# Three stages of a deformable convolution in one block, with the next stage's first gathers issued early and one PSUM buffer less

## The chip, the cores and the metric

The kernel runs on one core of a Trainium2 chip. The metric is the device time of one execution in microseconds. Before the change three timed runs took 3559.53, 3540.35 and 3557.5 us (median 3557.5), and one further execution was profiled.

## The reference

The input is 8 images of 512 x 52 x 52 in float32. Two deformable convolutions follow each other, each with a batch norm and a leaky ReLU, and the input is added at the end.

```python
def _dcnv2(x, w_off, b_off, w, b, k, pad):
    om = conv(x, w_off, pad) + b_off           # offsets y, offsets x, mask for each of k*k taps
    oy, ox = om[:, :P], om[:, P:2 * P]
    mask = sigmoid(om[:, 2 * P:])
    val = _bilinear(x, oy + base_y, ox + base_x) * mask[:, None]   # four corners, weighted
    return einsum('ncphw,ocp->nohw', val, w) + b
def _bn_lrelu(x, g, b, m, v):
    y = (x - m) * (g / sqrt(v + EPS)) + b
    return where(y > 0, y, 0.1 * y)
h = _bn_lrelu(_dcnv2(x, w_off1, b_off1, w1, b1, 1, 0), g1, bb1, m1, v1)   # 512 -> 256 channels, 1 tap
h = _bn_lrelu(_dcnv2(h, w_off2, b_off2, w2, b2, 3, 1), g2, bb2, m2, v2)   # 256 -> 512 channels, 9 taps
return x + h
```

The offsets depend on the data, so every bilinear sample is a gather. Matrix products are made from three products each, of an upper and a lower half of both operands.

## The kernel before, in words

The 21632 pixels are cut into 169 tiles of 128 pixels, with a pixel on a partition. Three stages run one behind the other. Each is a block of its own, with five instruction programs (one for each engine) and a barrier at its end, and the second block reuses the memory of the first.

Stage one multiplies x by the first weights, before sampling, and writes the result to `table1` in DRAM. Rows of that table hold two neighbouring lines, so one gathered row pair gives all four corners of a sample. It runs in 13 chunks of 13 tiles. ACT makes the upper half of x (L344), DVE the lower (L450), PE multiplies (L326), ACT copies out (L352). DVE also computes where stage two samples (`sample_plan`, in two parts, at L180 to L202) and splits the second weights.

Stage two gathers a row of `table1` for each pixel (POOL, L603, eight slots), blends it (ACT scales the near columns into PSUM at L669, DVE adds the far columns at L771, then the lines at L784 and L792), applies the ReLU, writes `table2`, and computes the offsets of the second convolution with PE, ACT and DVE. Per chunk they end as a plan (weights and rows for nine taps), which SP writes to DRAM (L592). At its start DVE writes constants (L760 to L766).

Stage three is the second convolution. Four tiles make a super; there are 41 such supers and two smaller ones, and each has nine taps, 387 taps in all. A unit is one tile at one tap. For a unit POOL gathers a row (L1011, 18 slots), ACT scales the near columns in place (L1024), DVE adds the far ones (L1070), ACT scales the first line into `val` (L1031), DVE adds the second (L1077, semaphore `sampled`). These four operations run staggered by up to three units. For a tap PE transposes the units (L1129) into `psum_val`, ACT copies them as the upper half `val_hi` (L1037), DVE subtracts for the lower half `val_lo` (L1084), and PE multiplies (L1142, 24 matmuls of 512 columns). Behind the ninth tap ACT evacuates four blocks to `z_sb` (L1046), DVE applies the ReLU (L1091) and adds the residual (L1101), and SP stores.

The order on each engine is written out by hand in a function `step(it, r)` per engine. It is unrolled for the first 18 taps and for the last ones; between them a loop runs 18 taps (two supers) in a pass. In step r, PE transposes tap r and multiplies tap r-2; ACT makes the upper half of tap r-3 ahead of unit 1, DVE the lower half ahead of unit 2; evacuation, ReLU and residual stand in taps 4 and 5 of the next super. `psum_val` has two buffers, `val_hi` and `val_lo` three.

Of the kernel before, what the change touches and what calls it, by code (L numbers as in the profile page):

```python
# [8 lines left out]
C_MID = C_OUT // 2  # L9
# [18 lines left out]
VALS = 3  # L28
TABLE_ROWS = PIXELS + WIDTH
# [9 lines left out]
SLOTS = 8  # L39

# [24 lines left out]
def deformable_kernel(nc, x, w1, norm1, w_off2, w2, norm2, norm2_col, b_off1, b_off2, where, grid,  # L65
# [16 lines left out]
    with ExitStack() as ctx:  # L82
# [7 lines left out]
        early = ctx.enter_context(ExitStack())  # L90

        def early_sb(name, shape, dt=f32):
            return early.enter_context(nc.sbuf_tensor(name, shape, dt))

        w2_hi = sb("w2_hi", [P, SLABS, C_OUT], f32r)
        w2_lo = sb("w2_lo", [P, SLABS, C_OUT], f32r)
        val_hi = sb("val_hi", [P, VALS, KT2, BLOCK_PX], f32r)
        val_lo = sb("val_lo", [P, VALS, KT2, BLOCK_PX], f32r)
# [7 lines left out]
        plan_sb = early_sb("plan_sb", [P, CHUNK + 1, PLAN])  # L106
        area_a = early_sb("area_a", [P, KT1 * CHUNK_PX + KT1 * N1])
# [4 lines left out]
        Q_SIZE = P + CHUNK_PX + WIDTH  # L112
        area_b = early_sb("area_b", [P, SLOTS * 4 * C_MID + Q_SIZE])
# [13 lines left out]
        C_SIZE = 4265  # L127
        area_c = early_sb("area_c", [P, C_SIZE])
# [20 lines left out]
        fold = part(DY)[0:3 * DY + 1, :]  # L149
# [6 lines left out]
        psum_t = early.enter_context(nc.psum_tensor("psum_t", [P, 8 * 512], f32))  # L156

        gather_cleared = sem("gather_cleared")

# [53 lines left out]

        def table_writes(eng, table, source, c, half, written):
# [7 lines left out]

        with ExitStack() as phase:
            def sem(name):
                return phase.enter_context(nc.semaphore(name))

            y_stage = phase.enter_context(nc.sbuf_tensor("y_stage", [P, CHUNK, C_MID], f32))
            w1_hi = phase.enter_context(nc.sbuf_tensor("w1_hi", [P, KT1, N1], f32r))
            w1_lo = phase.enter_context(nc.sbuf_tensor("w1_lo", [P, KT1, N1], f32r))
# [8 lines left out]
            table_written = [sem("table_written_a"), sem("table_written_b")]  # L238
# [5 lines left out]
            w2_split = sem("w2_split")  # L244
            om_ready = sem("om_ready")
            gate_ready = sem("gate_ready")
            chain = sem("chain")
            setup = sem("setup")
            block = phase.enter_context(nc.Block())
# [18 lines left out]
            @block.sync  # L268
            def _(sp):
# [27 lines left out]
            @block.gpsimd  # L297
            def _(pool):
# [15 lines left out]
            @block.tensor  # L314
            def _(pe):
# [16 lines left out]
            @block.scalar  # L332
            def _(act):
# [13 lines left out]
                def copy_y(c, j):  # L347
                    for half, (j0, n) in enumerate(HALVES):
                        if j == j0:
                            act.wait_ge(table_written[half], (c + 1) * 32)  # L350
# [4 lines left out]
                    for half, (j0, n) in enumerate(HALVES):  # L355
                        if j == j0 + n - 1:
                            act.wait_ge(y_copied, c * CHUNK + 6 + j0 + n)
                            table_writes(act, table1, y_stage, c, half, table_written[half])
# [23 lines left out]
                for half in range(2):  # L382
                    act.sem_inc(table_written[half], 32)
                act.wait_ge(edge_written, 64)
                chunk(0, first=True)
                with act.Fori(1, CHUNKS - 1) as c:
                    chunk(c)
                chunk(CHUNKS - 1, last=True)
# [3 lines left out]
                for half in range(2):  # L392
                    act.wait_ge(table_written[half], (CHUNKS + 1) * 32)

            @block.vector
            def _(dve):
# [57 lines left out]
                def plan(nth):  # L454
# [4 lines left out]
                    def link_in_plan(ins):  # L459
                        steps[0] += 1  # L460
                        ins.then_inc(chain, 1)
                        dve.wait_ge(chain, nth * PLAN_STEPS_1 + steps[0])
# [18 lines left out]

                chunk(0, first=True, slabs=range(0, 4))
# [3 lines left out]
                with dve.Fori(4, CHUNKS - 1) as c:  # L486
                    chunk(c)
                chunk(CHUNKS - 1, last=True)
                plan(1)


        with ExitStack() as phase:
            def sem(name):
                return phase.enter_context(nc.semaphore(name))

# [696 lines left out]
```

## Time and profile before

| quantity | value |
|---|---|
| timed runs | 3540.35 to 3559.53 us, median 3557.5 |
| profiled execution | 3550.21 us |
| its span, first to last instruction | 3548.4 us |
| mean granted clock of TensorE | 0.934 |
| busy share of PE, DVE, ACT, POOL | 88%, 78%, 70%, 64% |
| instructions | 53440 |

The span is what lies between the first and the last instruction; the execution's own time has 1.8 us around it. Busy time counts instructions that compute or move data, not waits. Matmuls are pipelined, and their ends are modelled, so that a busy PE need not be at its peak; what says more is the distance of the same instruction from one tap to the next. Stage one lies at 0 to 308 us, stage two at 311 to 698 us, stage three from there to the end.

### The profile page before, as it was taken

The numbers are of one execution on the slowest core, as the hardware profiler recorded it, in microseconds if no ns is written. First come the engines' busy times: TensorE is split into PE (matmuls) and PEld (weight loads), VectorE is DVE, ScalarE is ACT, GpSimd is POOL, SyncE is SP. The second block draws the span as 40 slices with busy tenths as digits, with TensorE's granted clock in tenths as the row PEclk, the third lists the DMA queues.
The fourth block names the chain that finished last, engine by engine and source line by source line (L and its number), as shares of the span: only waits on it lengthen the run. The fifth ranks groups of instructions, "written<-read, shape, count | busy, mean of one in ns | idle before, by whom it ended". The sixth has DMA issues, their size and how long they took to land.

```text
span 3548.4 us, 53440 instructions
## 1 busy us (share of the span) xinstructions
PE 3136.2 (88%) x15660; PEld 2524.3 (71%) x15660; DVE 2776.5 (78%) x4851; ACT 2490.3 (70%) x4737; POOL 2268.0 (64%) x1701
## 2 busy tenths in 40 slices
PE   6996888669899898899899899889899889889889
PEld 6995444357777786677687677678678778768679
DVE  6546999678788787787787788779779778779777
ACT  4565777567777686677687677668668677668666
POOL 0002444277787787777687687787687778777674
PEclk9998999879999899999899999999899999899899
DMA  9998999898898899888998998998998988998885
GB/s 308 326 338 291 381 390 361 291 335 310 311 324 313 316 320 333 297 308 292 328 323 301 334 328 289 344 335 291 329 334 290 329 317 309 328 341 285 322 285 214
DMA packets 455983, 1126.69 MB, mean 318 GB/s; under 512 B 42716, under 2 KB 201564, under 8 KB 455696
## 3 DMA queue, kind: packets, MB, share of 16 engines
q0 software_dynamic: 244672, 891.09, 70.1%
q1 hardware_dynamic: 122960, 145.46, 12.1%
q10 hardware_dynamic: 88192, 88.61, 7.3%
q14 instruction: 131, 1.07, 0.1%
q8 instruction: 28, 0.46, 0.1%
HBM read 987.98 MB, written 137.04 MB: 317 GB/s over the span
## 4 chain that ended last, share of the span: by engine, by line
PE 62%; issue 9%; DVE 4%; another core or an unknown queue 2%; ACT 2%; DMA 1%; POOL 0%; DVEq 0%; ACTq 0%; POOLq 0%
PE psum_acc L1142 53%; PE psum_val L1129 9%; DVE gather L1070 2%; DMA gather<-table,plan_in 1%; DVE val L1077 1%; ACT gather L1024 1%; DVE val_lo L1084 1%; DVE z_sb L1091 0%; ACT val L1031 0%; ACT val_hi L1037 0%; DVE stage L1101 0%; POOL gather L1011 0%; ACT z_sb L1046 0%; DVEq L1068 0%
## 5 line engine op out<-in xcount | busy, mean ns | idle before, releaser
L1011 POOL DMA_INDIRECT gather<-table,plan_in x1521 | 2102.1, 1382 | 739.2 <-issue 434.6
L1070 DVE SCALAR_TENSOR_TENSOR gather<-gather,plan_in 128x512 f32<-128x512 f32 x1521 | 1134.3, 746 | 569.0 <-ACT gather L1024 423.0
L1142 PE MATMUL psum_acc<-val_hi,w_hi 128*128 128x512 f32 (+2 forms) x3096 | 1261.5, 407 | 95.4 <-issue 51.2
L1142 PE MATMUL psum_acc<-val_lo,w_hi 128*128 128x512 f32 (+2 forms) x3096 | 1228.7, 397 | 44.6 <-issue 43.6
L1142 PE MATMUL psum_acc<-val_hi,w_lo 128*128 128x512 f32 (+2 forms) x3096 | 1227.5, 396 | 37.6 <-issue 37.2
L1024 ACT ACTIVATE gather<-gather,plan_in 128x512 f32<-128x512 f32 x1521 | 1088.1, 715 | 186.7 <-DMA gather<-table,plan_in 136.1
L1031 ACT ACTIVATE val<-gather,plan_in 128x256 f32<-128x256 f32 x1521 | 761.2, 501 | 153.9 <-DVE gather L1070 141.0
L1142 PEld LDWEIGHTS psum_acc<-val_hi,w_hi 128*128 128x128 f32 x3096 | 599.5, 194 | 230.0 <-issue 74.9
L1077 DVE SCALAR_TENSOR_TENSOR val<-gather,plan_in,val 128x256 f32<-128x256 f32 x1521 | 727.7, 478 | 0.0
L1142 PEld LDWEIGHTS psum_acc<-val_lo,w_hi 128*128 128x128 f32 x3096 | 600.3, 194 | 171.5 <-issue 66.1
L1142 PEld LDWEIGHTS psum_acc<-val_hi,w_lo 128*128 128x128 f32 x3096 | 598.4, 193 | 173.2 <-issue 52.9
L1037 ACT ACTIVATE val_hi<-psum_val 128x1024 fp32r<-128x1024 f32 (+2 forms) x387 | 386.7, 999 | 298.3 <-remote 254.2
L1129 PE MATMUL psum_val<-ident,val 128*128 128x128 f32 x3042 | 419.7, 278 | 115.0 <-issue 109.6
L1129 PEld LDWEIGHTS psum_val<-ident,val 128*128 128x128 f32 x3042 | 363.6, 143 | 179.3 <-issue 133.5
L1084 DVE TENSOR_TENSOR val_lo<-psum_val,val_hi 128x1024 fp32r<-128x1024 f32 (+2 forms) x387 | 463.9, 1199 | 5.0 <-ACT val_hi L1037 4.8
L603 POOL DMA_INDIRECT area_b<-table,area_c x169 | 161.0, 953 | 441.3 <-issue 306.7
L631 PE MATMUL psum_t<-area_a,area_c 128*96 128x408 f32 (+1 forms) x624 | 247.7, 521 | 0.0
L326 PE MATMUL psum_t<-w_hi,val_hi 128*128 128x260 f32 x676 | 199.7, 295 | 40.4 <-DVE val_lo L450 39.7
L1046 ACT ACTIVATE z_sb<-psum_acc,bias 128x512 f32<-128x512 f32 (+2 forms) x172 | 116.4, 677 | 157.8 <-remote 85.3
L450 DVE TENSOR_TENSOR val_lo<-area_a,val_hi 128x512 fp32r<-128x512 f32 x169 | 115.5, 691 | 122.9 <-ACT val_hi L344 122.8
L326 PE MATMUL psum_t<-w_hi,val_lo 128*128 128x260 f32 x676 | 194.3, 287 | 0.0
L326 PE MATMUL psum_t<-w_lo,val_hi 128*128 128x260 f32 x676 | 194.2, 287 | 0.0
(92 smaller groups left out, 1884.5 us busy)
## 6 DMA issues: line engine op xcount, KB each, us to landing
stage<-x SPq DMA_DIRECT2D x68, 512.0 KB
out<-stage SPq DMA_DIRECT2D x136, 256.0 KB
area_a<-x SPq DMA_DIRECT2D x68, 384.0 KB, 6.4
gather<-table,plan_in POOLq DMA_INDIRECT x1521
table<-y_stage ACTq DMA_DIRECT2D x26, 896.0 KB, 6.8
table<-y_stage ACTq DMA_DIRECT2D x26, 768.0 KB, 6.2
table<-area_a ACTq DMA_DIRECT2D x14, 896.0 KB
area_a<-x SPq DMA_DIRECT2D x22, 512.0 KB, 4.8
```

Source lines behind the costliest of these rows:

```text
L326: last = nc.tensor.matmul(y_bank(j), a[:, X_SLOT[j], k, :], b[:, k, :], start=(k == 0 and a is x_hi and b is w1_hi), stop=(k == KT1 - 1 an ...
L603: nc.gpsimd.indirect_dma_start(gather1[:, t % SLOTS, :], None, table1, bass.IndirectOffsetOnAxis(ap=index1[:, t:t + 1], axis=0))\
L631: last = nc.tensor.matmul(out_rows[:, :, to:to + w], woff_sb[:, kt, dx, :], h_rows[:, :, at:at + w], start=(nth == 0 and kt == 0), stop=(n ...
L1011: nc.gpsimd.indirect_dma_start(gather2[:, slot(r, i), :], None, table2, bass.IndirectOffsetOnAxis(ap=row.bitcast(u32), axis=0))\
L1024: nc.scalar.activation(near, near, ACT.Identity, scale=weight(r, i, 0)).then_inc(near_scaled, 1)
L1031: nc.scalar.activation(val[:, r % VALS, i, :], gather2[:, slot(r, i), 0:C_MID], ACT.Identity, scale=weight(r, i, 2)).then_inc(line_scaled, 1)
L1037: nc.scalar.activation(val_hi[:, r % VALS, :, 0:n], psum_val[:, r % 2, :, 0:n], ACT.Identity).then_inc(hi_ready, 1)
L1070: nc.vector.scalar_tensor_tensor(out=near, in0=gather2[:, slot(r, i), 2 * C_MID:4 * C_MID], scalar=weight(r, i, 1), in1=near, op0=ALU.mult ...
L1077: nc.vector.scalar_tensor_tensor(out=v, in0=gather2[:, slot(r, i), C_MID:2 * C_MID], scalar=weight(r, i, 3), in1=v, op0=ALU.mult, op1=ALU. ...
L1084: nc.vector.tensor_tensor(val_lo[:, r % VALS, :, 0:n], psum_val[:, r % 2, :, 0:n], val_hi[:, r % VALS, :, 0:n].bitcast(f32), ALU.subtract)\
L1129: last = nc.tensor.transpose(psum_val[:, r % 2, kt, i * P:(i + 1) * P], val[:, r % VALS, i, kt * P:(kt + 1) * P], ident[:, :])
L1142: last = nc.tensor.matmul(psum_acc[:, oc, 0:n], a[:, w, oc * P:(oc + 1) * P], b[:, r % VALS, kt, 0:n], start=(w == 0 and a is w2_hi and b ...
```

## The change

All three stages become functions that return five programs, and a single block runs them one behind the other on each engine; the barriers between the stages are gone. Memory is one arena, in which the eight slots of stage two are also the first slots of stage three, and the others lie over the areas of stages one and two.

- POOL issues the first eight gathers of stage two when the first plan part (`chain1`) and five of the chunk writes are done, and the rest when the whole table is written. It issues the first eight gathers of stage three when stage two gives their slots free; from the ninth on they wait for all of `table2` and for the last plan.
- SP loads the first two plans of stage three after the second chunk of stage two.
- The constants are written by DVE in stage one, ahead of the last chunk; the bias is copied to PSUM by ACT there.
- In stage three the near columns go to two PSUM banks (`psum_near`) instead of back into the gather slot, with a wait for the addition two units back. `psum_val` has one buffer, `val_hi` and `val_lo` two. PE multiplies tap r-1 behind the transposes of r; upper and lower half of tap r-2 stand ahead of unit 2; evacuation, ReLU and residual move to taps 3 and 4.

```diff
-        val_hi = sb("val_hi", [P, VALS, KT2, BLOCK_PX], f32r)
+        val_hi = sb("val_hi", [P, 2, KT2, BLOCK_PX], f32r)
...
+        psum_acc = psum_t[:, 0:4 * 512].rearrange("p (k n) -> p k n", k=KT1)
+        psum_val = psum_t[:, 4 * 512:6 * 512].rearrange("p (k n) -> p k n", k=KT2)
+        psum_near = psum_t[:, 6 * 512:8 * 512].rearrange("p (v n) -> p v n", v=NEARS)
...
                 with dve.Fori(4, CHUNKS - 1) as c:
                     chunk(c)
+                constants()
                 chunk(CHUNKS - 1, last=True)
...
+                    if c == 1:
+
+                        sp.wait_ge(plan_written, 16)
+                        for s in range(2):
+                            load_plan(sp, s)
...
                 for t in range(TILES):
+                    if t == 0:
+
+                        pool.wait_ge(w2_split, SLABS)
+                        pool.wait_ge(chain1, PLAN_STEPS_1)
+                        for half in range(2):
+                            pool.wait_ge(table1_written[half], (FIRST_CHUNKS + 1) * 32)
+                    if t == SLOTS:
+
+                        pool.wait_ge(chain1, 2 * PLAN_STEPS_1)
...
+                        elif u < SLOTS:
+
+                            if u == 0:
+                                for b in range(2):
+                                    for half in range(2):
+                                        pool.wait_ge(table2_written[b][half], FIRST_CHUNKS // 2 * 32)
+                            pool.wait_ge(sampled1, TILES - SLOTS + u + 1)
+                        elif u == SLOTS:
...
+                            pool.wait_ge(chain2, PLACES)
...
                     act.wait_ge(gathered[slot(r, i)], landings(it, r, i))
-                    near = gather2[:, slot(r, i), 0:2 * C_MID]
-                    nc.scalar.activation(near, near, ACT.Identity, scale=weight(r, i, 0)).then_inc(near_scaled, 1)
+                    if not isinstance(it, int) or unit(r, i) >= NEARS:
+                        act.wait_ge(lines_ready, units_to(it, r, i) - NEARS)
+                    nc.scalar.activation(psum_near[:, unit(r, i) % NEARS, :], landing(r, i)[:, 0:2 * C_MID],
+                                         ACT.Identity, scale=weight(r, i, 0)).then_inc(near_scaled, 1)
...
-                        if i == 1 and exists(it, r - 3):
-                            upper(it, r - 3)
+                        if i == 2 and exists(it, r - 2):
+                            upper(it, r - 2)
...
-                        if i == 2 and exists(it, r - 3):
-                            lower(it, r - 3)
+                        if i == 2 and exists(it, r - 2):
+                            lower(it, r - 2)
...
-                    if exists(it, r - 2):
-                        pe.wait_ge(lo_ready, taps_to(it, r - 2))
+                    if exists(it, r - 1):
+                        pe.wait_ge(lo_ready, taps_to(it, r - 1))
...
-                    if exists(it, r - 2):
-                        multiply(it, r - 2)
-
-                position(pe, step, after=2)
+                    if exists(it, r - 1):
+                        multiply(it, r - 1)
+
+                position(pe, step, after=1)
```

## Rows read from the trace of the kernel before

**Rows 1.** Busy time by stretch: us, busy and count per engine, granted clock, DMA share, GB/s
```profile
770.00:3490.00 2720.00, 2475.61 (x11820) 2020.72 (x11819) 2190.91 (x3638) 1980.96 (x3475) 2043.29 (x1470) 0.94 0.89 316
1540.00:1560.00 20.00, 14.53 (x55) 11.28 (x54) 13.59 (x23) 11.43 (x20) 9.12 (x9) 0.83 0.84 314
```

**Rows 2.** Waits of PE, 770 to 3490 us: us in total, times, longest
```profile
PE psum_acc L1142 <- ACT z_sb L1046: 42.9, 13, 5.6
PE psum_val L1129 <- DVE val L1077: 3.5, 5, 0.9
```

**Rows 3.** Timeline of PE, transposes: start, us, operation
```profile
1520.22 1.03 PE L1129 MATMUL psum_val<-ident,val 128*128 128x128 f32 x8
1532.92 1.03 PE L1129 MATMUL psum_val<-ident,val 128*128 128x128 f32 x8
```

**Rows 4.** Timeline of ACT and DVE behind the first of these
```profile
1521.65 1.03 ACT L1037 ACTIVATE val_hi<-psum_val 128x1024 fp32r<-128x1024 f32 x1 [1.40 <-PE psum_val L1129]
1524.39 1.22 DVE L1084 TENSOR_TENSOR val_lo<-psum_val,val_hi 128x1024 fp32r<-128x1024 f32 x1
1526.18 0.48 DVE L1077 SCALAR_TENSOR_TENSOR val<-gather,plan_in,val 128x256 f32<-128x256 f32 x1
```

**Rows 5.** Timeline of DVE, two pairs of additions, and a residual ahead of one
```profile
1501.81 0.74 DVE L1070 SCALAR_TENSOR_TENSOR gather<-gather,plan_in 128x512 f32<-128x512 f32 x1
1502.86 0.75 DVE L1070 SCALAR_TENSOR_TENSOR gather<-gather,plan_in 128x512 f32<-128x512 f32 x1
...
1551.07 0.68 DVE L1101 TENSOR_TENSOR stage<-z_sb,stage 128x512 f32<-128x512 f32 x1
1551.67 0.74 DVE L1070 SCALAR_TENSOR_TENSOR gather<-gather,plan_in 128x512 f32<-128x512 f32 x1
```

**Rows 6.** Waits of ACT, 770 to 3490 us
```profile
ACT val_hi L1037 <- remote: 237.8, 33, 16.5
...
ACT gather L1024 <- DMA gather<-table,plan_in: 121.3, 108, 3.6
ACT z_sb L1046 <- remote: 85.3, 14, 15.1
...
ACT gather L1024 <- issue: 43.9, 42, 4.3
```

**Rows 7.** Timeline of DVE and PE, last chunk of stage one, start of stage two
```profile
285.49 0.52 DVE L180 TENSOR_TENSOR area_c<-area_c,boff 128x351 f32<-128x351 f32 x1
...
290.34 0.32 DVE L202 TENSOR_TENSOR area_c<-area_c 128x117 uint32<-128x117 f32 x1
...
291.44 0.39 PE L326 MATMUL psum_t<-w_hi,val_hi 128*128 128x260 f32 x1 [3.25 <-DVE val_lo L450]
...
307.61 0.23 DVE L202 TENSOR_TENSOR area_c<-area_c 128x52 uint32<-128x52 f32 x1
311.41 0.54 DVE L760 COPY area_c<-ident 32x32 f32<-32x32 f32 x3 [3.57 <-PEq L223]
...
314.65 1.59 DVE L766 MEMSET area_b<- 1x1844 f32 x1 [0.42 <-issue]
...
321.51 0.75 DVE L771 SCALAR_TENSOR_TENSOR area_b<-area_b,area_c,psum_t 128x512 f32<-128x512 f32 x1 [0.51 <-issue]
...
323.30 0.74 DVE L771 SCALAR_TENSOR_TENSOR area_b<-area_b,area_c,psum_t 128x512 f32<-128x512 f32 x1
```

**Rows 8.** Timeline of DVE, POOL, ACT and PE at the start of stage three
```profile
697.17 0.49 DVE L835 TENSOR_TENSOR plan_sb<-area_c 128x126 f32<-128x126 f32 x2 [1.42 <-ACT area_c L721]
702.95 0.94 POOL L1011 DMA_INDIRECT gather<-table,plan_in  x1 [38.82 <-DMA plan_in<-plan]
710.10 0.72 ACT L1024 ACTIVATE gather<-gather,plan_in 128x512 f32<-128x512 f32 x1 [12.96 <-DMA gather<-table,plan_in]
733.76 0.78 PE L1142 MATMUL psum_acc<-val_hi,w_hi 128*128 128x512 f32 x1
```

**Rows 9.** Timeline of PE, transposes among the ReLUs of a super
```profile
2293.05 1.09 PE L1129 MATMUL psum_val<-ident,val 128*128 128x128 f32 x8 [0.89 <-DVE val L1077]
```

## The prediction before the run

> **What bounds the kernel now.** I read the windows first. From 770 to 3490 us, three quarters of the span, the third stage runs; PE is busy 2475.6 of 2720 us there at a mean granted clock of 0.94, DVE 2190.9 and ACT 1981.0 [rows 1]. The waits of PE say what the 244.4 us of idle time are: 42.9 us for an evacuation by ACT and only 3.5 us for a sampled value from DVE [rows 2]; the rest, 198 us, is "issue", a wait for nothing that the profile shows, and comes in runs of short gaps, mostly once in a pass of the loop. So PE sets the pace, and ACT and DVE hold it up almost nowhere. The reader is to keep that 3.5 in mind: it is the cover that this change cuts.
>
> The pace is read from the transposes of a tap, the same tap position every time: 12.70 us lie between two that are two taps apart, so 6.35 us a tap [rows 3]. Transposing takes 1.03 of it, the 24 matmuls 5.32.
>
> How far DVE is ahead of PE stands in one chain. The transposes at 1520.22 end at 1521.25; ACT, which had waited 1.40 us for them, copies the upper half at 1521.65, DVE makes the lower half at 1524.39, and its second instruction after that, a line addition, ends at 1526.66 [rows 4]. This addition completes the tap whose transposes stand at 1532.92 [rows 3]. When ACT is as far ahead as the buffers let it be, a tap is thus ready 6.26 us before PE takes it. DVE needs that reserve: a quiet tap costs it 5.34 us (from the start of the lower half to the end of the line addition 2.27 [rows 4], less the 0.08 by which neighbours overlap, and three more pairs of additions at 1.05 [rows 5]), but after each super the four leaky ReLUs and four residuals, 0.60 apart [rows 5], put 4.8 us on top within two taps.
>
> **The change, part by part.**
>
> *One buffer and one tap of lag less (the term that decides).* `psum_val` loses its second copy, `val_hi` and `val_lo` their third, and the matmuls of tap r-1 instead of r-2 follow the transposes of r. The transposes now also wait for the lower half of the tap just ahead. From the end of one set of transposes it takes 0.40 + 1.03 us (ACT) and 2.27 us (DVE) until the next tap is sampled, 3.70 us; PE has 5.32 us of matmuls to fill that. The reserve falls from 6.26 to 1.62 us. In a quiet tap that is enough, so the 6.35 stays. At the end of a super it is not. Count from the end of the transposes of tap 1: lower half at 1.43, its pair done at 3.62, ReLU 0 at 4.22, pair 5.27, ReLU and residual 6.47, pair 7.52, ReLU and residual 8.72, pair 9.77, ReLU and residual 10.97, and from there 2.27 more for the next lower half and the pair behind it: tap 3 is sampled at 13.24. PE wants it after 5.32 + 1.03 + 5.32 = 11.67. It waits 1.57 us. There are 43 supers, so 42 such places: 66 us. Waiting behind PE's transposes are its own matmuls, for which ACT then waits, so nothing is won back. The ends: 0, if something else delays PE there anyway; 4.8 x 42 = 202, if no reserve is left. I take the walk.
>
> *Waits of ACT that PE never felt.* ACT waits 121.3 us in 108 pieces for a gather and 43.9 us in 42 pieces for nothing shown [rows 6]. The mean of 1.1 us is under the new reserve, the longest (3.6 and 4.3) are not, and a few come in a row. Ends 0 and 165; nearer to the mean than to the longest, I take 15. The 237.8 us that ACT waits ahead of the upper half (longest 16.5 [rows 6]) fall together with PE's own "issue" stalls; now PE, when its stall ends, also has to see upper half, lower half and pair. Ends 0 and 3.7 us for each of the 21 passes of the loop, 78; I take 15. Evacuations: 85.3 us of unexplained waits of ACT [rows 6], of which PE already pays 42.9 [rows 2]; ends 0 and 42, I take 10. Both are read as bounds, since no row has them in the new order.
>
> *Near columns to PSUM.* ACT's scaling keeps its form and writes where stage two writes; DVE reads one operand there. One fused addition costs 0.75 us in stage three [rows 5], and 0.75 and 0.74 in stage two, where that operand is in PSUM [rows 7]: no difference. The new wait of ACT, for the addition two units back, holds back only instructions that need that addition anyway. Gain and loss 0. The Trainium skill ("Perfetto Trace Analysis", Optimizing Scalar/DVE Operations) has DVE pay about 125 ns on PSUM against 60 on SBUF. By it, 65 ns on each of the eight pairs of the walk would add 0.5 us to each of 42 waits, an estimate of 22 us; the rows disagree, and I go by them.
>
> *First seam.* Now the plan ends at 307.84, a barrier and the constants follow, and the additions run at an even pace, 1.79 us a tile, from the third tile at 321.51 on [rows 7]. Afterwards eight gathers land during the last chunk, the constants are gone, and the first scaling follows the plan directly. The third addition then comes 0.8 (one scaling) + 2 x 1.79 us after the plan, at 312.2 instead of 321.5: 9.3 us. Against it, the constants, 4.8 us of DVE (311.41 to 316.24 [rows 7]), now stand ahead of the last chunk. When the first plan took DVE there from 285.49 to 290.66, 5.2 us, PE stood for 3.25 [rows 7]; in the same proportion the constants cost 3.0. Ends 0 and 4.8. Gain 6.3. The gathers are covered by the DMA queues' idle time at the end of stage one; without that cover the ninth is late, some 2 us.
>
> *Second seam.* The last plan is done at 697.66, the first gather issues at 702.95 and is used at 710.10, the first matmul starts at 733.76 [rows 8]. Afterwards eight units lie ready when the plan is done. Pairs at 1.05 from 698.0: tap 0 is sampled behind the addition of unit 6, at 705.4; transposes at half clock 2.0; upper, lower, pair 3.7; transposes 2.0; first matmul at 713.1. Unit 8 is gathered from 697.7 on and takes 7.15 us like the first one [rows 8], 704.9, ahead of its use. Gain 20.7. Ends 13 (the unit of 8 comes late and PE's code again stalls as after 740) and 27. What is moved on SP is two small plan loads, past nothing that waits; the residual loads go behind the last plan, where they run beside gathers as before.
>
> The sum: + 66 + 15 + 15 + 10 - 6.3 - 20.7 = + 79 us on the profiled execution's own 3550.2 us (span 3548.4 and 1.8 around it), 3629 us. The median of the three runs is 7 us above that execution; I don't add it.
>
> **Rivals.**
>
> *A, faster: one buffer is enough.* PE's stalls at the loop end and ACT's late evacuations already leave the holes into which the ReLUs fall, and with PE late the gathers catch up. For it: 244 us of PE idle time exist [rows 1]. Against it: at 2293.05 PE waits 0.89 us for DVE in the very tap after such ReLUs, with the reserve of before [rows 9]. Only the seams are left: 3550 - 27 = 3523, to 3545 with the small terms. It decides as long as the wait per super stays under 27.1 / 42 = 0.65 us. The Trainium skill ("TensorE: Matmul & The Clock Gate", HAM oscillation) tells of a kernel to which double buffering in PSUM gave no further gain; that is this rival's outcome, and no row here shows it.
>
> *B, slower still: the clock drops after each new wait.* Twenty us in which PE waits twice for an evacuation and stands 5.5 us have a granted clock of 0.83 [rows 1]: by that, 6.8 us of them at the lower level of 1.2 GHz, in which PE does half, 3.4 us lost. With half of that at each of 42 places, 71 us more: 3700. Against it: my wait is 1.57 us, and in part split over two taps.
>
> *C: the seams don't close*, since the early gathers are held up by a semaphore that comes late. Then 27 us come on top: 3656. Little speaks for it; the rows of the last gathers and of the plan are 15 to 35 us apart.
>
> **How the numbers follow.** The forecast, with small terms between their bounds, 3575 to 3680: 0.44. B, 3680 to 3760: 0.18. C, which lies in the forecast's own range, has 0.05 of that. A, below 3540: 0.25. Between A and the forecast, 3540 to 3575: 0.11. Beyond 3760: 0.02. A measurement of this kernel tells 0.5% from no change, 18 us about 3557.5. So faster 0.25, same 0.12, slower 0.63. The range reaches from A's upper part to B: 3523 to 3740 leaves out about 0.18. The forecast's own range stands in it at 3575 to 3680.
>
> **What would show it.** In the new kernel's waits PE's transposes wait for DVE's line addition or lower half with some 60 to 110 us in all, at least 40 times (3.5 us before); ACT's waits for the transposes grow in number. The third stage is about 100 us longer from its first matmul to the end, and its first matmul stands some 27 us earlier. If PE's waits for DVE stay under 30 us, the walk is wrong. If the granted clock of the third stage is below 0.92, B holds. If the fused addition exceeds 790 ns, PSUM has a price.

## The result, and the profile after

The changed kernel takes 3531.8 us (median of 11 runs, 3515.1 to 3545.2) against 3554.4 for the kernel before (11 runs, 3528.2 to 3564.8): a ratio of 0.9936 [0.991, 0.9962]. It is faster by 0.6%; the forecast was 3629 us, slower by 2%. The profiled execution took 3521.5 us with a span of 3519.7, against 3550.2 and 3548.4. Lines of the new kernel: 1039 gathers, 1052 the scaling of the near columns, 1060 the line scaling, 1066 and 1112 upper and lower half, 1075 evacuations, 1097 and 1105 the two additions, 1156 transposes, 1169 matmuls.

The seams first. Timeline of the new kernel, DVE, POOL and PE at the ends of stages one and two:

```profile
317.07 0.23 DVE L241 TENSOR_TENSOR arena<-arena 128x52 uint32<-128x52 f32 x1
318.22 0.75 DVE L793 SCALAR_TENSOR_TENSOR arena<-arena,psum_t 128x512 f32<-128x512 f32 x1 [0.92 <-ACT psum_t L704]
...
691.40 0.49 DVE L860 TENSOR_TENSOR plan_sb<-arena 128x126 f32<-128x126 f32 x2 [1.42 <-ACT arena L756]
...
707.70 0.78 PE L1169 MATMUL psum_t<-val_hi,w_hi 128*128 128x512 f32 x1
```

The first matmul of stage three stands at 707.70 instead of 733.76 [rows 8], 26.1 us earlier. From the start of DVE's last step on the last plan (L860, before L835) it follows after 16.3 us instead of 36.6. The first plan is done 9.5 us later than before (its last step stands at 307.61 in [rows 7]), the last plan 5.8 us earlier.

From that first matmul to the end of the span stage three takes 2812.0 us, and took 2814.6 before. Windows view of the new kernel, columns as in [rows 1]:

```profile
770.00:3490.00 2720.00, 2468.40 (x11875) 2002.15 (x11874) 2183.73 (x3646) 1988.61 (x3481) 1461.19 (x1464) 0.98 0.88 316
```

PE is idle for 251.6 of these 2720 us, and was for 244.4. But the idle time has other names. Waits of PE, then of ACT, in the same stretch of the new kernel:

```profile
PE psum_t L1156 <- DVE arena L1105: 189.6, 121, 2.9
PE psum_t L1169 <- ACT z_sb L1075: 48.2, 62, 4.8
PE psum_t L1169 <- issue: 12.6, 10, 4.2
```

```profile
ACT val_hi L1066 <- remote: 479.1, 108, 6.6
ACT psum_t L1052 <- DVE arena L1097: 94.7, 70, 2.3
ACT val_hi L1066 <- PE psum_t L1156: 69.6, 70, 3.1
```

The wait for DVE, 3.5 us before [rows 2], is 189.6 us; the 198 us of "issue" are down to 12.8. ACT's wait ahead of the upper half is 479.1 us in 108 pieces, where it was 237.8 in 33 [rows 6]. Its wait for a gather, 121.3 us in [rows 6], has no row any more; the 43.9 us of "issue" ahead of the same scaling are 55.7 now, in 182 pieces of 0.5 us at most.

How such a stall looks stands in the timeline of the new kernel, of two taps in a row (the second with its stall; PE's matmuls of L1169 left out):

```profile
1726.23 1.03 PE L1156 MATMUL psum_t<-ident,arena 128*128 128x128 f32 x8
...
1727.37 1.01 ACT L1066 ACTIVATE val_hi<-psum_t 128x1024 fp32r<-128x1024 f32 x1
...
1732.58 1.03 PE L1156 MATMUL psum_t<-ident,arena 128*128 128x128 f32 x8
...
1735.66 0.94 POOL L1039 DMA_INDIRECT arena<-table,plan_in  x1 [0.30 <-issue]
1738.29 1.03 ACT L1066 ACTIVATE val_hi<-psum_t 128x1024 fp32r<-128x1024 f32 x1 [5.48 <-remote]
...
1739.35 1.22 DVE L1112 TENSOR_TENSOR val_lo<-psum_t,val_hi 128x1024 fp32r<-128x1024 f32 x1 [5.19 <-ACT val_hi L1066]
...
1741.75 1.15 PE L1156 MATMUL psum_t<-ident,arena 128*128 128x128 f32 x8 [2.53 <-DVE arena L1105]
...
1742.40 1.09 POOL L1039 DMA_INDIRECT arena<-table,plan_in  x1 [5.80 <-DVE arena L1105]
```

In the first tap the upper half begins 0.11 us after the transposes end (1727.26). In the second it begins 4.68 us after they end (1733.61), and the trace names no cause on this core. DVE waits for ACT, PE waits for DVE, and POOL, which had run ahead as far as its slots let it, waits for DVE too. A stall of the kernel before, its timeline of POOL and ACT:

```profile
1610.68 0.94 POOL L1011 DMA_INDIRECT gather<-table,plan_in  x1 [0.30 <-issue]
...
1614.33 0.69 ACT L1046 ACTIVATE z_sb<-psum_acc,bias 128x512 f32<-128x512 f32 x1 [15.07 <-remote]
```

There ACT stands for 15.07 us (waits of over 8 us come mostly once in a pass of the loop), and PE works in short pieces meanwhile. Now there are two to three shorter stalls in every super.

The trace also holds the times at which semaphores were counted up, and they show what ACT waits for. In the stall of the new kernel the count of the transposes that end at 1733.61 comes at 1738.26, 0.03 us before ACT starts; PE had begun 21 further matmuls by then. In the stall of the kernel before the transposes of 1599.00 end at 1600.03, and their count comes at 1614.13. The ends of matmuls are modelled; the 21 further matmuls say that the delay is not the model's. So in this stall neither ACT nor PE's work is slow: PE's count is late. From 770 to 3100 us, of the counts of transposes that the trace has, 101 of 218 are more than 1 us late in the new kernel (5.3 at most) and 49 of 280 in the kernel before (20.9 at most). Those of ACT and DVE come within 0.01 us of the end of their instruction in both.

Both stalls shown end shortly after POOL's last gather of a run (1.7 and 2.7 us after it). Of ACT's unexplained waits of over 2 us from 770 to 3100 us, 83 of 95 end in a pause of POOL of over 1 us, or in the gather ahead of it, in the new kernel, and 19 of 31 in the kernel before. This alone shows no cause, since a stall also keeps the slots full for which POOL waits; that is where the experiments begin.

### The profile page after: what moved, and what is told of

Read it like the earlier page. It is cut to its first block, busy times and chain, and to the rows that moved or that the text cites. A ratio compares the mean times of both kernels' runs of the same rounds, so it can differ in the third digit from the quotient of the medians.

```text
span 3519.7 us, 53591 instructions
## 1 busy us (share of the span) xinstructions
PE 3133.2 (89%) x15660; PEld 2505.0 (71%) x15660; DVE 2766.6 (79%) x4851; ACT 2495.9 (71%) x4737; POOL 1682.2 (48%) x1701
## 4 chain that ended last, share of the span: by engine, by line
PE 22%; issue 21%; ACT 21%; DVE 20%; another core or an unknown queue 13%; ACTq 1%; DMA 1%; DVEq 0%; SPq 0%
ACT arena L1060 11%; PE psum_t L1169 10%; ACT psum_t L1052 7%; DVE arena L1097 5%; PE psum_t L355 5%; PE psum_t L667 3%; DVE arena L1105 3%; PE psum_t L1156 3%; DVE z_sb L1119 2%; ACT val_hi L1066 2%; DVE arena L793 2%; DVE val_lo L1112 2%; DVE arena L817 1%; DVE arena L809 1%
## 5 line engine op out<-in xcount | busy, mean ns | idle before, releaser
L1039 POOL DMA_INDIRECT arena<-table,plan_in x1521 | 1516.1, 997 | 1301.9 <-DVE arena L1105 847.0
L1169 PE MATMUL psum_t<-val_hi,w_hi 128*128 128x512 f32 (+2 forms) x3096 | 1263.5, 408 | 63.9 <-ACT z_sb L1075 48.2
L1169 PE MATMUL psum_t<-val_lo,w_hi 128*128 128x512 f32 (+2 forms) x3096 | 1215.5, 393 | 4.0 <-issue 3.7
L1169 PE MATMUL psum_t<-val_hi,w_lo 128*128 128x512 f32 (+2 forms) x3096 | 1215.7, 393 | 2.5 <-issue 2.4
L1052 ACT ACTIVATE psum_t<-arena,plan_in 128x512 f32<-128x512 f32 x1521 | 1044.1, 687 | 156.4 <-DVE arena L1097 95.0
L1097 DVE SCALAR_TENSOR_TENSOR arena<-arena,plan_in,psum_t 128x512 f32<-128x512 f32 x1521 | 1124.5, 739 | 17.6 <-ACT psum_t L1052 9.1
L1060 ACT ACTIVATE arena<-arena,plan_in 128x256 f32<-128x256 f32 x1521 | 755.6, 497 | 0.0
L1169 PEld LDWEIGHTS psum_t<-val_hi,w_hi 128*128 128x128 f32 x3096 | 596.2, 193 | 220.4 <-ACT z_sb L1075 93.3
L1105 DVE SCALAR_TENSOR_TENSOR arena<-arena,plan_in 128x256 f32<-128x256 f32 x1521 | 726.0, 477 | 0.0
L1169 PEld LDWEIGHTS psum_t<-val_hi,w_lo 128*128 128x128 f32 x3096 | 592.4, 191 | 129.7 <-issue 6.5
L1169 PEld LDWEIGHTS psum_t<-val_lo,w_hi 128*128 128x128 f32 x3096 | 595.7, 192 | 108.5 <-issue 4.7
```

The costliest lines, as they stand in the source:

```text
L1039: nc.gpsimd.indirect_dma_start(landing(r, i)[:, :], None, rows, bass.IndirectOffsetOnAxis(ap=row.bitcast(u32), axis=0))\
L1052: nc.scalar.activation(psum_near[:, unit(r, i) % NEARS, :], landing(r, i)[:, 0:2 * C_MID], ACT.Identity, scale=weight(r, i, 0)).then_inc(n ...
L1060: nc.scalar.activation(val[:, r % VALS, i, :], landing(r, i)[:, 0:C_MID], ACT.Identity, scale=weight(r, i, 2)).then_inc(line_scaled, 1)
L1097: nc.vector.scalar_tensor_tensor(out=landing(r, i)[:, 0:2 * C_MID], in0=landing(r, i)[:, 2 * C_MID:4 * C_MID], scalar=weight(r, i, 1), in1 ...
L1105: nc.vector.scalar_tensor_tensor(out=v, in0=landing(r, i)[:, C_MID:2 * C_MID], scalar=weight(r, i, 3), in1=v, op0=ALU.mult, op1=ALU.add).t ...
L1169: last = nc.tensor.matmul(psum_acc[:, oc, 0:n], a[:, w, oc * P:(oc + 1) * P], b[:, r % 2, kt, 0:n], start=(w == 0 and a is w2_hi and b is ...
```

## The experiments

Three theories were set against each other. One: the 16 DMA engines are full (a share of 0.89) and hold up what runs beside them. Two: the new short waits are a cost of the thinner buffers, and the old stalls went for a reason of their own, the one block or the arena. Three: both kinds are one thing, caused by gathers that POOL issues as fast as slots come free, and only their form depends on the buffers. "Without stalls" below means that ACT's unexplained waits ahead of the upper half are nearly gone. All stretches compared are 770 to 3100 us, since the fastest kernels end soon after 3200; in it ACT's wait "remote" for the upper half is 197.8 us in the kernel before and 414.1 in the new one:

```profile
ACT val_hi L1037 <- remote: 197.8, 26, 16.5
```

```profile
ACT val_hi L1066 <- remote: 414.1, 92, 6.6
```

**Half a row, in the new kernel and in the old.**

```diff
-                            landing(r, i)[:, :], None, rows,
+                            landing(r, i)[:, 0:2 * C_MID], None, rows,
```

(DVE's far addition then reads the near half a second time.) 

> The new kernel, but each gather of the third stage fetches half of its row (the far columns are read from the near half, so the output is another). Theory T1: PE, and ACT waiting for PE's transposes, are held up while the DMA engines are full; that makes most of the 190 us which PE then waits for the line addition. With half the bytes the engines are never full: these waits fall under 80 us, and the time goes from 3520 to about 3280 us (387 taps of 6.35, 50 for evacuations, 66 for the ReLUs of my walk, behind 708). Theory T2: the waits are the lost buffer alone, whatever the DMA engines do: they stay over 150 us, and the time stays within 30 us of 3520.

> The kernel before, with half of each row gathered in the third stage in the same way (output another). T1: the once-per-pass stalls of PE ('issue', 195 us) and ACT's unexplained waits (238 + 85 us) are stalls under full DMA engines: PE's fall under 40 us, and the time goes from 3550 to about 3260 us. T2: those stalls belong to the start of the loop's pass (its code), not to the data: PE keeps over 150 us of 'issue', the time stays over 3500.

One run each: 3465.9 and 3517.8 us. The DMA share fell from 0.89 to 0.60 in both; ACT's unexplained waits were still 305.2 us in the new kernel (414.1 with whole rows), and 146.4 and 141.1 (upper half, evacuation) in the old one (197.8 and 77.3). Full DMA engines aren't the cause.

**The one block, with the old buffers of stage three:** two copies of `psum_val`, three of `val_hi` and `val_lo`, the matmuls of tap r-2, the near columns in the slot.

```diff
-        psum_val = psum_t[:, 4 * 512:6 * 512].rearrange("p (k n) -> p k n", k=KT2)
+        psum_val = psum_t[:, 4 * 512:8 * 512].rearrange("p (b k n) -> p b k n", b=2, k=KT2)
...
-                    if exists(it, r - 1):
-                        multiply(it, r - 1)
+                    if exists(it, r - 2):
+                        multiply(it, r - 2)
```

> The new kernel (one block, early gathers, constants moved) with the third stage's buffers of before: two psum_val, three val_hi and val_lo, matmuls two taps behind, near columns in the gather slot. T1: the stalls under full DMA engines come back in their old form, once per pass; the sum is the same, 3515 to 3535 us, as fast as the new kernel. T2: the old stalls went with the old block, the new waits with the reserve: neither is left, and the time is 3320 to 3380 us. My first walk alone (66 us of waits less): about 3455.

3500.2 us, where the kernel before took 3514.0 on the same chip: 0.9956 [0.9915, 0.9998], overlapping with the new kernel's ratio. The waits of PE and of ACT in it:

```profile
PE psum_t L1174 <- issue: 116.7, 98, 6.1
PE psum_t L1161 <- issue: 42.6, 50, 4.1
...
PE psum_t L1161 <- DVE arena L1110: 10.1, 9, 3.6
```

```profile
ACT vals L1069 <- remote: 169.3, 25, 16.3
ACT arena L1055 <- DMA arena<-table,plan_in: 140.1, 142, 3.4
```

This is the pattern of before [rows 2, 6], with one block and one arena. So buffers, lag and the place of the near columns, changed together, decide the form of the stalls, and about nothing of the time. The second theory falls.

**Gathers at PE's pace.** A block here is six matmuls of PE, a quarter of a tap. POOL may be 22 blocks ahead of PE:

```diff
+            PACE = 22
+                        if not isinstance(it, int) or u >= PACE:
+                            pool.wait_ge(multiplied, it * ROUND_TAPS * KT1 + blocks(r, i) - PACE)
```

> The new kernel, where POOL issues each gather of the third stage only when PE has finished the block of matmuls 22 blocks back (one gather for each block, 1.33 us apart) instead of whenever a slot is free. T1: the gathers come evenly, at about 370 of 410 GB/s, the DMA engines are full less often, and the time falls to 3300 to 3420 us with PE's waits for the line addition under 120 us. T2: no less waiting, as the waits are the buffer's: 3520 or slower, since gathers come later.

3232.9 us, 0.9191 [0.9148, 0.9233]. One added wait is worth more than ten times the whole change. Windows view, waits of PE, and waits of ACT for the upper half, all of 770 to 3100 us (PE's lines are 7 further down than in the new kernel):

```profile
770.00:3100.00 2330.00, 2270.22 (x11276) 1872.73 (x11275) 2095.61 (x3487) 1909.72 (x3331) 1490.88 (x1409) 1.00 0.97 354
```

```profile
PE psum_t L1176 <- ACT z_sb L1082: 29.5, 26, 2.9
PE psum_t L1163 <- DVE arena L1112: 26.6, 34, 0.8
```

```profile
ACT val_hi L1073 <- PE psum_t L1163: 162.1, 156, 2.4
...
ACT val_hi L1073 <- remote: 35.2, 15, 3.8
```

The reader is to see three things. The DMA share is higher than ever, 0.97, and the stalls are nearly gone (of PE's counts of transposes 26 of 193 are over 1 us late, 2.9 at most): again not the bytes. PE's wait for DVE is 26.6 us in 34 pieces of 0.8, at most one in a super, and each ends 0.2 us after the start of a ReLU or residual on DVE: this is what is left of the wait that the prediction's walk gave to the lost PSUM buffer. And the granted clock of the stretch is 1.00, where it was 0.97 in the new kernel.

**Pause, fewer slots, tiny rows, another semaphore.** Four variants of the new kernel ask what about the gathers does it.

```diff
+                        for _ in range(4):
+                            pool.wait_ge(gather_cleared, 1)
```

> The new kernel with four waits that are long fulfilled behind each gather on POOL, so that gathers can't follow each other as closely as the 1.25 us of a catch-up; nothing couples them to PE. Theory T3 (rate): ACT and PE stand still while POOL catches up with gathers back to back, whatever they weigh; with a pitch nearer to the 1.59 us that a tap needs, part of the 414 us of ACT's unexplained waits goes, and the time falls to 3300 to 3450. Theory T4 (depth): it is the number of gathers asked for ahead (up to 18) that does it; a small pause changes nothing, 3500 to 3530.

3596.3 us, 1.0209 [1.0164, 1.0254]; ACT's unexplained waits stayed (461.7 us). The added waits did not space the gathers: in the trace they still follow each other at 1.25 us (1499.93, 1501.17, 1502.42). POOL's 661.5 us behind its own queue (L1037, which stands between the wait for a slot and the gather) are no new idle time either: its wait for DVE's slots fell from 713.0 to 159.5 us, and all its idle time is 1106 us, in the new kernel 1071. So this run tells nothing on spacing, and why it is slower stays open.

```diff
-GATHERS = 18
+GATHERS = 12
```

> The new kernel with 12 gather slots in the third stage in place of 18. T4: with at most 12 gathers underway the stalls shorten, 3250 to 3400 us. T3: the catch-up after each ReLU has the same pitch, only from nearer; the time stays at 3490 to 3530, and a gather that is late now costs more.

3462.2 us, 0.9856 [0.9821, 0.9892]; ACT's unexplained waits are 309.1 us. A shorter run ahead helps a little.

```diff
-                            landing(r, i)[:, :], None, rows,
+                            landing(r, i)[:, 0:4 * C_MID if isinstance(it, int) and u < GATHERS else 32], None, rows,
```

> The new kernel, free running, where from the 19th gather of the third stage on only 32 of a row's 1024 elements are fetched (the rest of a slot keeps old data, so the output is another). Theory D (data under way): the stalls of ACT and PE need bytes on their way, if fewer than half a row; with a 32nd of them they are gone, ACT's unexplained waits in 770 to 3100 us fall under 60 us and the time is 3230 to 3280. Theory I (issue): POOL's issuing itself holds up the others; the waits stay over 250 us and the time over 3430.

One run, 3478.8 us. Windows view and ACT's wait, 770 to 3100 us:

```profile
770.00:3100.00 2330.00, 2137.16 (x10296) 1750.21 (x10295) 1910.24 (x3185) 1741.09 (x3039) 1289.94 (x1288) 0.97 0.16 43
```

```profile
ACT val_hi L1066 <- remote: 307.3, 73, 6.3
```

A DMA share of 0.16 instead of 0.89, and still 307.3 us: the stalls do not hang on the bytes. By its ratio to the kernel before on its chip (0.9835) this single run is some 36 us faster than the new kernel. That need not be the bytes: half rows, twelve slots and the spread ReLUs below leave much the same waits (305.2, 309.1 and 311.0 us).

```diff
-                            pool.wait_ge(sampled, units_to(it, r, i) - GATHERS)
+                            pool.wait_ge(lines_ready, units_to(it, r, i) - GATHERS + 4)
```

> The new kernel, free running, where POOL learns that a slot is free from the count of DVE's fused additions (four units on) instead of from the count of line additions on which PE's transposes wait too. If two engines waiting on one count is what delays PE's news to ACT, the stalls go: 3230 to 3330 us. If not, each gather only comes about 1 us later: 3490 to 3540.

3470.7 us, 0.9821 [0.9705, 0.9938], unexplained waits 365 us: it isn't that POOL waits for the count that PE's transposes wait for.

**How much pace?** The same wait with other numbers:

```diff
-            PACE = 22
+            PACE = 32
```

> The paced new kernel with 32 blocks in place of 22: POOL still waits for PE's count ahead of each gather, but in even running the count is reached 1.5 taps before the slot is free, so the slots decide when a gather is issued. Theory S (spacing): what helps is that gathers no longer follow the free slots; here they do, the stalls come back, 3480 to 3530 us. Theory C (coupling): what helps is that POOL can't run on while PE's signals are late; here it still can't for long, 3230 to 3330.

> The paced new kernel with 26 blocks in place of 22, that is about where the free slot and PE's count come together. If the stalls come as soon as the slots decide, part of them is back: 3290 to 3450 us. If only far looser pacing (32) brings them, 3220 to 3250.

With 32 it takes 3606.0 us, 1.0156 [1.0113, 1.0198], and the stalls are back, 458.0 us; it is slower even than the new kernel without the wait, which was not explained. With 26 it takes 3229.4 us, 0.9138 [0.9032, 0.9245], without stalls (40.8 us). So that POOL waits for PE isn't enough: it has to be held back before its slots do it.

**The old kernel, and the old buffers, at PE's pace.** The same wait, 26 blocks, in the kernel before and in the one block with old buffers:

> The kernel before with gathers at PE's pace (26 blocks back, since its matmuls are two taps behind; three blocks, old buffers, near columns in the slot). If the once-per-pass stall of before is the same thing as the new kernel's short ones, it goes too: 3220 to 3270 us, PE's 'issue' waits under 40 us in 770 to 3100 us. If it is of its own kind (the loop's start), PE keeps over 120 us of it and the time stays over 3400. Beside the paced new kernel (3233) it shows what the change is worth with the stalls gone: seams 27 to 33 us, less what one buffer costs (about 30 us by that kernel's waits for DVE): between 0 and 30 us slower than it.

> One block and early gathers with the third stage's old buffers (as run before this), and gathers at PE's pace, 26 blocks back. T3 and T4 alike: the seams' gain without the cost of one buffer, 3195 to 3225 us, PE's waits for the line addition under 5 us; if the near columns in PSUM are what keeps POOL's gathers short, they grow to some 1.3 us here, POOL has under 0.2 us of slack in 1.59, and the time is 3230 to 3300.

3383.3 us, 0.9632 [0.9597, 0.9666], and 3375.7 us, 0.9607 [0.9575, 0.9639]. The long stalls go (ACT's "remote" for the upper half: 4.8 and 3.6 us in place of 197.8 and 169.3). That the old stalls, too, end with the pace, and that in both kinds PE's counts are late, is what makes them one thing. PE's own idle time goes only in part: of its 167.9 us of "issue" in this stretch of the kernel before, 73.9 are left with the pace, and 48 of 263 recorded counts of transposes are still over 1 us late, though by 7.6 at most. Both kernels stay some 150 us above the paced new kernel, and wait elsewhere; neither reached the time foreseen for it. The waits of PE, then of ACT, in the kernel before with the pace:

```profile
PE psum_val L1136 <- DVE val L1084: 64.7, 46, 3.8
PE psum_val L1136 <- issue: 58.8, 39, 3.7
PE psum_acc L1149 <- issue: 15.1, 16, 1.8
```

```profile
ACT gather L1031 <- DMA gather<-table,plan_in: 299.0, 287, 3.7
ACT gather L1031 <- issue: 105.0, 85, 4.4
```

**Near columns back in the slot, in the paced new kernel.**

```diff
-                    nc.scalar.activation(psum_near[:, unit(r, i) % NEARS, :], landing(r, i)[:, 0:2 * C_MID],
+                    nc.scalar.activation(landing(r, i)[:, 0:2 * C_MID], landing(r, i)[:, 0:2 * C_MID],
```

> The paced new kernel with the near columns scaled in the gather slot again; one buffer, early gathers and the pace stay. Theory N: the near columns in PSUM are what shortens POOL's issue of a gather from 1.36 to 1.0 us, since then DVE's fused addition reads one operand less from SBUF; without it POOL has no slack in 1.59 us a unit, ACT waits for gathers again, and the time is 3360 to 3400, as with the old buffers. Rival B: it is the old buffers (two taps' lag, gathers later by four blocks) that cost the 143 us between the two paced kernels; then this one stays within 25 us of 3233.

3358.9 us, 0.9456 [0.9418, 0.9495]: 126 us above the paced kernel (94 by the two ratios, since the chips differ). The gathers by line, POOL, 770 to 3100 us (busy, mean ns of one; then idle ahead), first of this kernel, then of the paced one:

```profile
L1046 POOL DMA_INDIRECT arena<-table,plan_in x1341 | 1799.5, 1342 | 532.3 <-issue 316.0 <-PE psum_t L1174 147.0 <-DVE arena L1110 56.7
```

```profile
L1046 POOL DMA_INDIRECT arena<-table,plan_in x1409 | 1492.5, 1059 | 839.6 <-issue 367.0 <-PE psum_t L1176 276.4 <-DVE arena L1112 196.2
```

An issue takes 1342 ns when DVE's fused addition has both big operands in SBUF, 1059 when one is in PSUM. A tap has four: 5.4 us and the 0.30 between them four times, 6.6 in all, more than the 6.35 that PE needs; so POOL is late. With 1059 it is 5.4. ACT's output moved with DVE's operand in this run, but the single gathers of the kernel before tell the two apart: in 770 to 3100 us, all 202 gathers beside which DVE ran nothing with two big SBUF operands took 0.94 us (0.95 at most), also when ACT was busy, and the other 1059 took 1.48 on the mean. Part of the stalls is back here, too: 94.3 us of ACT's unexplained waits.

**No early gathers, in the paced new kernel.** Stage two's and stage three's first gathers wait for the whole plan and table of the stage ahead again.

```diff
-                        pool.wait_ge(chain1, PLAN_STEPS_1)
+                        pool.wait_ge(chain1, 2 * PLAN_STEPS_1)
...
+                                pool.wait_ge(chain2, PLACES)
```

> The paced new kernel without early gathers: POOL's first gather of stage two waits for the whole of the first table and the whole first plan, that of stage three for the whole second table and the last plan. All else, the constants in stage one too, as it is. If the seams are worth what my sum and the traces say (first matmul of stage three 26 us earlier, start of stage two), it is 20 to 30 us slower than the paced kernel beside it, 3253 to 3263; if stage two's early gathers only collide with the end of stage one, 8 to 15 us.

3265.8 us, 0.9203 [0.9166, 0.924]. By ratio this can't be told from the paced kernel. In the traces the first matmul of stage three stands at 733.21 instead of 709.47, 23.7 us later, and the span is 29.4 us longer; ACT's unexplained waits are 87.9 us in it, where they were 35.2.

**ReLUs spread, evacuations earlier.** With and without the pace:

```diff
-            EVACUATE = {3: {0: 0, 1: 1, 2: 2, 3: 3}}
-            RELU = {3: {2: 0, 3: 1}, 4: {0: 2, 1: 3}}
-            RESIDUAL = {3: {3: 0}, 4: {0: 1, 1: 2, 2: 3}}
+            EVACUATE = {2: {2: 0, 3: 1}, 3: {0: 2, 1: 3}}
+            RELU = {3: {0: 0, 2: 1}, 4: {0: 2, 2: 3}}
+            RESIDUAL = {3: {1: 0, 3: 1}, 4: {1: 2, 3: 3}}
```

> The paced new kernel with the evacuations half a tap earlier (two behind the upper half in tap 2, two in tap 3, all ahead of the next upper half) and the ReLUs and residuals spread over taps 3 and 4, one for each unit. If the rest of PE's waits in the paced kernel (29.5 us for evacuations, 26.6 us for the line addition behind the ReLUs, from 770 to 3100 us) are what their lines say, they fall under 10 us each and the time is 3180 to 3205. If they only move, 3225 to 3240.

> The new kernel, free running, with evacuations half a tap earlier and ReLUs and residuals spread one to a unit. The stalls in the traces follow the ReLUs by one to three taps. If DVE's catch-up behind them sets the stalls off, spreading takes most of them away: 3230 to 3350 us. If they keep themselves going without it, 3470 to 3520.

With the pace: 3204.7 us, 0.903 [0.8995, 0.9065], the fastest of all, and by the two ratios some 322 us under the changed kernel. Its waits of PE, 770 to 3100 us:

```profile
PE psum_t L1163 <- DVE arena L1112: 31.7, 32, 1.2
PE psum_t L1163 <- issue: 11.8, 21, 1.2
```

The 29.5 us for evacuations are gone; the wait for DVE is as large as it was, so the spreading, within the same two taps, did nothing for it. Without the pace: 3433.3 us, 0.9715 [0.9572, 0.9859], and three quarters of the stalls stay (311.0 of 414.1 us). So the crowding of that work is not what makes them; that they come at the same places of each super is not explained by it.

## Why the prediction was wrong, step by step

*The step that failed is the sum for stage three: new waits put on top of the old idle time.* "PE sets the pace, and ACT and DVE hold it up almost nowhere" took the 198 us of "issue" [rows 2] as a property of PE that stays whatever DVE does. More than half of it belonged to a stall that the free running gathers make, shown by the pace: in the kernel before, one wait on POOL takes PE's "issue" from 167.9 to 73.9 us and ends the long stalls. When the buffers became fewer the same stall came up in another place, as PE waiting for DVE, 189.6 us, and the old name shrank to 12.8. The forecast had + 66 + 15 + 15 + 10 = + 106 us for stage three; measured, - 2.6. The row foreseen as proof (60 to 110 us of PE waiting for DVE, at least 40 times) came, larger, and proved nothing about the time: for that the sum of all of PE's waits has to be read, 244.4 and 251.6. The time lies in the stated range only in the part that the range gave to rival A, and it is faster where slower was forecast.

*The walk, 1.57 us per super.* The mechanism is there, at half the size: 0.8 us each in the paced kernel, 26.6 us in 34 places, where the stalls don't cover it. In the changed kernel it can't be told apart from them. The walk put every ReLU and residual of the two taps in DVE's way with no gap between; which of these terms is too large was not tried.

*ACT's waits, + 15 + 15 + 10.* The 121.3 us of waits for gathers were to reach PE; they vanished instead. PE's wait for evacuations, put at 10 more, grew by 5.3, from 42.9 to 48.2. The 237.8 us ahead of the upper half are the stalls themselves.

*Near columns to PSUM at nothing.* For the addition that is right: 739 ns now, 0.75 us before [rows 5]. The 65 ns more on PSUM that follow from the Trainium skill ("Perfetto Trace Analysis", Optimizing Scalar/DVE Operations) don't show here. The step missed who else profits. A gather's issue on POOL fell from 1392 to 997 ns in the stretch to 3100. It is worth nothing while the stalls rule (one block with the old buffers is as fast as the change), and some 94 to 126 us once POOL is paced (on one chip the kernel with near columns in the slot stands 93 us above the paced kernel without early gathers, which itself has the second seam's 23.7 us against it). The Trainium skill ("SBUF — State Buffer", SBUF: two separate sides) states that a DVE instruction with two SBUF inputs and a GpSimd instruction that reads SBUF shut each other out of a port pair that they share. The gather reads its list of rows from SBUF, and the trace agrees: 1342 against 1059 ns for one operand moved, and 0.94 us for each gather beside which DVE had no such instruction.

*First seam, 6.3.* Mis-sized. The constants were to make the first plan 3.0 us late; it is 9.5 late, 6.4 of them already at the end of its first part (297.11, before 290.66). Stage two's third addition stands at 321.19, where it stood at 321.51: a gain of 0.3 us. What was saved behind the plan (3.9 us from its end to that addition, before 13.7) was spent ahead of it. The 5.8 us by which the last plan is early all the same came within stage two, by a way that was not followed.

*Second seam, 20.7.* Right, 20.3 by the two traces (36.6 less 16.3), and 23.7 for both seams' early gathers by the run without them. Both seams together were put at 27.0 and gave 26.1; that the sum fits is in part luck, as 0.3 us came at the first seam and the other 5.5 within stage two, where nothing was foreseen.

*Rivals.* A, "only the seams are left, 3523 to 3545", has the time, 3521.5 profiled and 3531.8 as the median. Its reason, that PE's stalls leave holes into which the ReLUs fall, is near the truth in that the old idle time takes up the new, but its sign (a wait under 0.65 us per super) isn't met: PE waits 189.6 us for DVE in some 41 supers. B is out: the granted clock of the stretch rose from 0.94 to 0.98. C is out with the second seam.

*What stays open.* By which path the issuing of gathers holds up PE's counts, and with them ACT, isn't settled. What is shown: it isn't the bytes (0.16 share), nor the count that is shared, and it ends with a pace of 22 or 26 blocks and not of 32. Whether it ends because the gathers are spaced or because they are tied to PE was not separated, since the pause spaced nothing. A stall of the fetching of instructions has little for it: the instruction queue moved 131 packets in the kernel before and 42 in the new one, with the same idle time. A kernel without any wait of POOL on another engine was not tried.

## What to carry to other kernels

Idle time that the profile calls "issue" or "remote" is not a fixed cost: before a new wait is added on top of it, find one run that makes it vanish, and read the sum of an engine's waits rather than one row. Let a queue that runs ahead wait for the engine at the end of the chain, some blocks ahead, before its buffers run out; by the ratios that one wait was worth 7.5% of the changed kernel's time, and 3.7% of the kernel before's. When an operand moves to another memory, price it also for the instructions that get longer beside its reader, here POOL's gathers, and again after the largest stall is gone.

## What the runs showed of the hardware

While POOL issues gathers without a pace, the counts behind PE's transposes come late, by up to 5.3 us in the new kernel and 20.9 in the kernel before, and ACT waits 414.1 of 2330 us ahead of the upper half in the new kernel; with a thirty-second of the data it is still 307.3. Paced by PE, with the DMA engines at 0.97, it is 35.2, and the step from the transposes to ACT takes 0.05 us in the tap at 1508 us. In the kernel before a gather takes POOL 0.94 us beside a DVE that is idle or reads one of two operands from PSUM, and 1.48 on the mean beside DVE instructions with two operands in SBUF. A DVE operand in PSUM costs DVE nothing that can be seen (739 ns against 0.75 us), and in the paced kernel gives POOL 283 ns on each gather.
